# MoE routing stage: the rows of the first half turned earlier, one group normalised on VectorE, and the second softmax placed later among the top-k rounds

**Profiler page.** How to read it: one execution, slowest core, us unless ns; L and a number is a source line. 1 busy time by engine, 2 the same in 40 slices (tenths; PEclk the granted TensorE clock), 3 DMA queues, 4 the chain that set the end, 5 groups by cost and what they waited for, 6 DMA issues and landing times. The chain is left out here.

```text
span 3368.1 us, 51352 instructions
## 1 busy us (share of the span) xinstructions
PE 2976.3 (88%) x17022; PEld 1963.4 (58%) x17022; DVE 2408.2 (71%) x5587; ACT 1808.0 (54%) x3968; POOL 1466.5 (44%) x1464
## 2 busy tenths in 40 slices
PE   6999956999865899996579997799799999999989
PEld 3555545888532444443468886689455555555556
DVE  4888855887755777774767874224599999999964
ACT  2544443343554899996433333245366666666644
POOL 3555431332643777777413323322144444444432
PEclk9999978999986999998889996589899999999999
DMA  3000012110242110010221100000000000000001
GB/s 117 1 1 1 1 50 79 39 55 1 56 117 61 30 31 26 27 32 20 82 79 39 49 1 28 0 1 1 1 1 1 1 1 1 1 1 1 1 13 38
DMA packets 107381, 91.42 MB, mean 27 GB/s; under 512 B 20797, under 2 KB 95555, under 8 KB 104816
## 3 DMA queue, kind: packets, MB, share of 16 engines
q1 hardware_dynamic: 98832, 80.95, 7.8%
q0 software_dynamic: 6912, 6.37, 0.9%
q10 hardware_dynamic: 1376, 0.82, 0.1%
HBM read 57.60 MB, written 30.15 MB: 26 GB/s over the span
## 5 line engine op out<-in xcount | busy, mean ns | idle before, releaser
L2601 ACT ACTIVATE m_x_hT<-m_x_hid,wm_b 128x260 f32<-128x260 f32 x512 | 244.3, 478 | 374.3 <-PE m_x_hid L2540 374.3
L1410 POOL TENSOR_TENSOR c_tE<-c_tE,c_tDm 128x256 f32<-128x256 f32 x512 | 372.6, 729 | 139.1 <-ACT c_tE L1369 122.8
L1289 DVE TENSOR_REDUCE c_tM<-c_tpa 128x2 f32<-128x512 f32 x512 | 330.1, 681 | 127.6 <-PE c_tpa L1190 126.5
L1369 ACT ACTIVATE c_tE<-c_tpb 128x512 f32<-128x512 f32 x512 | 309.5, 606 | 32.1 <-PE c_tpb L1209 32.1
L2540 PE MATMUL m_x_hid<-m_x_xg,wm_w 128*128 128x260 f32 x1024 | 311.1, 386 | 1.7 <-DVE m_x_cols L2484 1.2
L2548 PE MATMUL m_x_yp<-m_x_hT,wm_w 128*128 128x260 f32 x1024 | 307.1, 383 | 0.0
L1750 POOL TENSOR_TENSOR b_wkv<-b_at,b_rec 128x512 f32<-128x512 f32 x128 | 163.1, 1274 | 306.3 <-DVE b_rec L1686 306.3
L1209 PE MATMUL c_tpb<-c_rQm,c_rK 101*128 101x256 f16 x1024 | 199.2, 276 | 26.0 <-ACT c_tE L1369 25.8
L1190 PE MATMUL c_tpa<-c_rK,c_rQm 96*128 96x256 f16 x1024 | 205.9, 284 | 17.9 <-DVE c_tM L1289 12.1
L1744 POOL TENSOR_TENSOR b_dt<-b_er,b_bt 128x512 f32<-128x512 f32 x128 | 163.3, 1276 | 128.8 <-DVE b_er L1670 95.5
L2548 PEld LDWEIGHTS m_x_yp<-m_x_hT,wm_w 128*128 128x128 f32 x1024 | 194.4, 190 | 29.7
(11 more groups left out here) (364 smaller groups left out, 7696.0 us busy)
## 6 DMA issues: line engine op xcount, KB each, us to landing
m_x_ir<-idx_d SPq DMA_DIRECT2D x16, 1040.0 KB, 7.1
xn_d<-m_r_xn SPq DMA_DIRECT2D x32, 256.0 KB, 2.3
m_x_xs<-xn_d SPq DMA_DIRECT2D x16, 512.0 KB, 4.1
c_rK<-k_d SPq DMA_DIRECT2D x32, 192.0 KB
c_rQm<-q_d SPq DMA_DIRECT2D x128, 48.0 KB
wm_w<-in_m_w SPq DMA_DIRECT2D x2, 2048.0 KB, 10.2
gate_d<-c_pgate SPq DMA_DIRECT2D x16, 256.0 KB, 11.2
q_d<-c_phi SPq DMA_DIRECT2D x32, 128.0 KB
```

The source lines that it names most:

```text
L1289: nc.vector.tensor_reduce(out=M[:, u % 2, 2 * h:2 * h + 2], in_=pa[:, h % 2], axis=AX.X, op=ALU.max).then_inc(s["max_done"], 1)
L1369: nc.scalar.activation(E[:, h % 8].rearrange("p a q -> p (a q)"), pb[:, h % 2, :], ACT.Exp).then_inc(s["exp_done"], 1)
L1410: nc.gpsimd.tensor_tensor(diag, diag, Dm[:, u % 2, h:h + 1, :].to_broadcast([P, 2, P]), ALU.mult).then_inc(s["dmul_done"], 1)
L2601: nc.scalar.activation(hT[:, e % 2, j, :], hid[:, c % 2, 0:QW], ACT.Gelu, bias=w["m_b1"][:, c:c + 1]).then_inc(s["gelu_done"], 1)
```

**Old kernel.**

| what | us |
|---|---|
| median of three runs | 3369.91 |
| the three runs | 3379.42, 3363.24, 3369.91 |
| the profiled execution, its own time | 3369.9 |
| its span | 3368.1 |
| busy TensorE, VectorE, ScalarE, GpSimd in the span | 2976.3, 2408.2, 1808.0, 1466.5 |
| first routing stage in the span | about 451 to 507 |
| second routing stage in the span | about 1626 to 1692 |

**Reference program.**

```python
x = x + _L0_ffn_ref(_layernorm(x, axis=-1), router_w, w1, b1, w2, b2)   # twice in the model

def _L0_ffn_ref(x, router_w, w1, b1, w2, b2):
    Bz, Sz, Dz = x.shape                             # 32, 256, 128
    E = router_w.shape[0]                            # 8 experts
    capacity = max(1, int(Sz * 2.0 / E) + 1)         # 65 tokens of each expert in each batch row
    scores = softmax(einsum('bsd,ed->bse', x, router_w), axis=-1)
    scores_t = swapaxes(scores, 1, 2)
    gate_vals, sel_idx = top_k(scores_t, capacity)
    tokens = x[b_idx, sel_idx]
    h = gelu(einsum('becd,edh->bech', tokens, w1) + b1[None, :, None, :])
    y = einsum('bech,ehd->becd', h, w2) + b2[None, :, None, :]
    return zeros_like(x).at[b_idx, sel_idx].add(y * gate_vals[..., None])
```

**Change tried.** Three things move within the routing stage. `by_row(0)` stands behind TensorE's step for group 10 in place of group 13. Group 6 is normalised by VectorE, between its moments of the fourth and the fifth piece, in place of ScalarE. And within the rounds of half 0, `fall(1)` and `shares(1)` stand ahead of rounds 6 and 7 in place of 5 and 6 (counted from 0), `take_rows(1)` behind `indices(0)` in place of ahead of round 8.

```diff
+        VECTOR = 6
@@ normalised(eng, g)
             if g in POOLS:
                 eng.wait_ge(s["xn_pool"], by_pool * GT)
+            elif g == VECTOR:
+                eng.wait_ge(s["xn_dve"], GT)
             else:
-                eng.wait_ge(s["xn_act"], (g + 1 - by_pool) * GT)
+                eng.wait_ge(s["xn_act"], (g + 1 - by_pool - (g > VECTOR)) * GT)
@@ vector
+            def normalise(g):
+                dve.wait_ge(s["shift_done"], piece_of(g) + 1)
+                place_free(dve, g)
+                for i in range(GT):
+                    n = g * GT + i
+                    nc.vector.tensor_scalar(xn[:, g % NX, i, :], k.X[:, n, :], k.rstd_all[:, n:n + 1], k.shift_all[:, n:n + 1],
+                                            ALU.mult, ALU.add).then_inc(s["xn_dve"], 1)
+
             for p in range(PIECES):
                 moments(p)
+                if p == piece_of(VECTOR) + 1:
+                    normalise(VECTOR)
             fall(0)
             shares(0)
             take_rows(0)
             for n in range(ROUNDS):
-                if n == ROUNDS - 4:
+                if n == ROUNDS - 3:
                     fall(1)
-                if n == ROUNDS - 3:
+                if n == ROUNDS - 2:
                     shares(1)
-                if n == ROUNDS - 1:
-                    take_rows(1)
                 best(0, n)
             indices(0)
+            take_rows(1)
             for n in range(ROUNDS):
                 best(1, n)
             indices(1)
@@ tensor
                 logits(g)
                 if g + 2 < NG:
                     turn_in(g + 2)
-                if g == NG - 3:
+                if g == HALF + 2:
                     by_row(0)
@@ scalar
-                if g + 2 < NG and g + 2 not in POOLS:
+                if g + 2 < NG and g + 2 not in POOLS and g + 2 != VECTOR:
                     normalise(g + 2)
```

More of the change, by code:

```diff
@@ L1991, in stage_route @@
     with ExitStack() as ctx:
-        s = sems(nc, ctx, tag, "ln_tick rooted shift_done xn_act xn_pool turned xT_ready wide logits copied lg_done peak fell exp_done total over "
+        s = sems(nc, ctx, tag, "ln_tick rooted shift_done xn_act xn_pool xn_dve turned xT_ready wide logits copied lg_done peak fell exp_done total over "
                  "share rows work stored0 stored1 stored2 stored3 top0 top1 out")
```

**Predicted.** It took VectorE's gapless 28.7 us to bound the routing stage's end, so the start of the rows' copy counts. Starting 5.2 us earlier in two stages saves 10.4 us, giving 3359.5 us, range 3351 to 3367 us.

**After the run.** The kernel needs nearly the same time, 0.22% less.

With the full change the kernel took 3359.58 us (median of 15 runs, 3352.26 to 3369.81); the kernel before took 3365.26 us (median of 15 runs, 3360.05 to 3379.42). The ratio is 0.9978, with a 95% interval of 0.9969 to 0.9988: 7.4 us less, between 4.0 and 10.4. Every number here is from executions in one and the same state, but for one of the longer routing stage in the experiments, 4446.52 us at a mean granted clock of 0.639, which is left out. The profiled execution took 3357.37 us, with a span of 3355.6 us and a mean granted clock of 0.932, as before.

The account below looks back on a forecast made before the run.

Parts of the forecast that it names:

- the end of the turning of group 12 plus a hand-over: Routing stage: turning ends at 1655.17, two transposes and hand-over take about 0.45 us, so the copy starts 5.2 us earlier.
- all else has finished when VectorE makes its last conversion: Routing stage's end: VectorE works gaplessly for 28.7 us to 1689.46, everything else being done before.
- Group 6 on VectorE: Routing stage: moving this normalising brings next to nothing, though ScalarE loses 1.65 us of work.
- ScalarE's wait for the shift: Routing stage: ScalarE's next normalising waits for GpSimd's shift until 1644.31, so losing 1.65 us of work only lengthens its wait.
- the 1 us of work forecast: Routing stage: VectorE pays about 1 us for group 6 where it has 10.43 us of idle time.
- About 1.7 us of slack: Second softmax, ahead of round 6: met near 1665, logits turned by 1663.35, so no new wait arises.
- the later place keeps the earlier start from running into a wait: Second softmax in the routing stage: its later place prevents a wait, with about 1.7 us of slack.
- 10.4 us were forecast for the two stages: Both routing stages: each shows the same 6.38 us wait and gains 5.2 us, 10.4 us in all.
- the way to slower: Experts and after: TensorE's clock half a per cent lower over 2976 us costs about 15 us, ending at 3375 us.

Follow-up runs that it names:

- the longer routing stage: Full change plus 60 more VectorE maxima ahead of the last conversion in each routing stage; 3400.26 us, ratio 1.0113 to the kernel before.

**Why the prediction was right, and where it was off.**

**The main cause.** The kernel became faster because TensorE turns the first half's rows earlier. Before, it turned them behind its step for group 13, though the shares it turns were ready 6 us before that; VectorE, which works from there to the end of the routing stage without a gap, waited. Behind group 10 the wait fell from 6.38 to 1.05 us in both routing stages, and the stages from 70.1 and 70.1 us to 64.9 and 64.7. With that move alone the stages were 65.0 and 64.7 us and the kernel was faster by 12.8 us (ratio 0.9962, 0.9948 to 0.9975); with everything but that move the stages stayed at 70.1 and 70.8 us and nothing was gained (1.0015). This is the cause, shown by both halves of the change.

**An operation that is ready waits for its place.** The prediction saw the wait in the order of TensorE's program and not in the data, and sized it from the end of the turning of group 12 plus a hand-over, 5.2 us earlier. The stages lost 5.2 and 5.4 us. The Trainium skill says the same of the queue in "PSUM — Partial Sum Buffer", section "Engine vs sequencer instructions": "MATMULs start and complete in program order". By that rule, the trace agrees: the shares stood ready at 1654.37 and were turned at 1660.34, behind the groups 12 to 15, by this row of the trace before (start, duration, engine, line, operation):

```profile
1660.34 0.38 PE L2190 MATMUL m_r_rows<-ident,m_r_sc 128*128 128x128 f32 x2
```

The forecast also said that all else has finished when VectorE makes its last conversion. SyncE's stores of the results follow it, but the experts' stage begins 3.2 us behind the conversion before and 3.1 us after, so this cost the sum nothing.

**Group 6 on VectorE.** The prediction gave it next to nothing for the time, since ScalarE's next normalising hangs on GpSimd's shift. That held: with the move of the rows put back, the stage didn't shrink. Its detail failed: ScalarE's wait for the shift was to grow by the 1.65 us of work that it lost, and it went from 1.95 to 1.88 us. The freed time turned into two waits of 0.72 us for turned groups ahead of ScalarE's copies, so ScalarE still arrived at the shift when it did before. VectorE paid 1.12 us for the four tiles and 0.91 us of waiting for a free place, and its idle time ahead of the first softmax fell from 10.43 to 8.43 us: about the 1 us of work forecast, and as much again of waiting that wasn't.

**The second softmax.** About 1.7 us of slack were forecast at its later place; the trace shows 1.65 (logits turned at 1647.41, reduction at 1649.06). The forecast also said that the later place keeps the earlier start from running into a wait. That failed: with the rows moved and the softmax at its old place, ahead of round 5, the logits were still 0.1 us early. The forecast's own figures would have said so: five rounds of 1.5 us behind a copy at 1655.6 end near 1663.5, with the logits turned by 1663.35.

**The sum and the time.** 10.4 us were forecast for the two stages and 10.6 measured in the traces. Of the whole kernel 7.4 us were measured (4.0 to 10.4), so the forecast gain stands at the far end of the interval. The forecast time of 3359.5 us agrees with the measured 3359.58 better than the steps deserve, and that is luck: it was taken from a median of three executions, 3369.91 us, and the median of fifteen of the same kernel is 3365.26, 4.7 us less, while the medians moved by 5.7 us, 4.7 less than the 10.4 forecast. The two errors cancel. What was at fault is to carry the whole sum of 10 us to the end, to a base known to no better than its three executions, 3363.24 to 3379.42.

**Whether the rest was given back.** Shortening both stages by 28.2 us in all, by moving the rows and leaving out six rounds of the second half, made the kernel 27.6 us faster (20 to 36); lengthening them by 28.5 us in all, with 60 further maxima in each, made it 31 to 44 us slower by its ratio, with its three executions 20.0 to 40.3 us above the kernel before. Neither shows that anything is given back, but neither is fine enough to tell whether some 3 us of 10.6 are lost. The lower TensorE clock, named as the way to slower, did appear after the change, though not where it was looked for first: the two experts' stages took 735.8 us in place of 733.8, and the recurrent stage 239.8 in place of 231.3, since TensorE stayed there at the lower of its two levels (0.50) for 174 us in place of 154. But that stage was at 238.8 and 239.9 us in two other kernels with the rows moved and at 231.4 in a third, whose routing stages were as short (129.3 to 129.8 us in all), so the shorter routing stages alone don't decide it; with one trace of each kernel it isn't known what does. The five kernels with the later softmax measured ratios 0.0002 to 0.0028 above what the length of their routing stages alone would give, the two with the rows moved and the softmax at its old place 0.0002 to 0.0007 below; whether the later softmax costs some 4 us elsewhere, and so explains the missing 3 us, isn't settled, and the traces show no such cost.

**What to carry to other kernels.**

Look for an operation whose input has been ready for microseconds and that only waits for its turn in an engine's program; moving it in that order costs no work, and its worth can be read from two rows if the engine that waits for it sets the end of the stage. Relieving an engine that then waits for another one gave nothing here: the freed time became another wait. Read a gain of a few tenths of a per cent from the length of the stage that was changed, and take the base of a forecast from more than three runs.

**What was not expected of the hardware.**

The recurrent stage, the same instructions in all eight kernels, took either 231.3 to 232.7 us (five traces, granted clock 0.66 or 0.67) or 238.8 to 239.9 us (three traces, 0.64), and nothing in between. In the five TensorE was at the lower level (0.50) for 154 to 157 us of it, in the three for 174 us, and at 1.00 from then on. This is as large as the whole effect of the change, so the spans of two single traces can't be compared for it.

Sixty further maxima of VectorE over 256 elements, put in to lengthen the stage, were each 0.41 us long in the trace. They started every 0.32 to 0.33 us when none waited for another, so they added 19 to 20 us to a stage, not 25; in the rounds of the top-k, where each step waits for the one before, a maximum starts 1.5 us after the last one with two other steps between (1661.22 and 1662.73 in the trace before).
